# A graph layer on one core: another order in the lead-in, and one normalised tile of four on GpSimd

### Which function is being tuned?

```python
def _L0_gnn_ref(node_feat, edge_index, edge_attr, W1, b1, W2, b2):
    src = edge_index[0]
    dst = edge_index[1]
    msg = jax.nn.relu(node_feat[src] + edge_attr)
    agg = jax.ops.segment_sum(msg, dst, num_segments=node_feat.shape[0])
    h = node_feat + agg
    h = jax.nn.relu(h @ W1 + b1) @ W2 + b2
    return jax.nn.relu(h)
...
x = _layernorm(x + _L0_gnn_ref(x, edge_index, edge_attr_128, L0_gnn_W1, L0_gnn_b1, L0_gnn_W2, L0_gnn_b2), axis=-1)
```

### What was edited?

Groups 1 to 3 are worked in two parts each; the second part of these (one window) is rectified by VectorE alone and summed as one float32 product instead of a high and a low one. TensorE gets more products whose results nobody reads (two at the end of the preparation, a wider `keep_warm`, and one more), transposes group 1's nodes before window 0 is there, and does window 2's transposes later. GpSimd gathers group 0's third window ahead of loading the second edge window; ScalarE instead of VectorE converts window 0's sources. From group 6 on GpSimd normalises one tile of the group six behind after its three gathers, ScalarE the other three; stores and the reuse of `z` wait for both. The per-group statistics have six buffers instead of four. Unlisted parts of the diff are declarations, waits and the calls in the last groups.

```diff
-EB, XB, ZB, YB, SB = 6, 6, 6, 4, 4
-X_FIRST, X_AHEAD = 4, 5
+EB, XB, ZB, YB, SB = 6, 6, 6, 4, 6
+X_FIRST, X_AHEAD = 2, 5
 GATHER_AHEAD = 3
-ACT_TILES = 2
+ACT_TILES, Y_BEHIND = 3, 6
+LAST_ACT_TILES = 2
 EA_FIRST, EA_AHEAD = 1, 5
-PARTS = {0: [slice(0, 2), slice(2, 3)], 1: [slice(1, 3), slice(0, 1)]}
+PARTS = {0: [slice(0, 2), slice(2, 3)], 1: [slice(1, 3), slice(0, 1)], 2: [slice(0, 2), slice(2, 3)], 3: [slice(0, 2), slice(2, 3)]}
+WHOLE = {1: 0, 2: 1, 3: 2}
...
             start_first_gather(nc, x, 1, c)
-            for i, k in enumerate(ORDER[:2]):
-                pool.wait_ge(start_ready, i + 1)
-                start_window(nc, pairs, k, c)
+            pool.wait_ge(start_ready, 1)
+            start_window(nc, pairs, ORDER[0], c)
             start_first_gather(nc, x, 2, c)
+            pool.wait_ge(start_ready, 2)
+            start_window(nc, pairs, ORDER[1], c)
...
             nc.tensor.matmul(sums_ps, ones_col[:, :], violations[:, :], start=True, stop=True).then_inc(flags_summed, 1)
+            for columns in (256, 128):
+                nc.tensor.matmul(prep_ps[1][:, 0:columns], ident[:, :], c["x_sb"][:, 0, :, :].rearrange("p t d -> p (t d)")[:, 0:columns],
+                                 start=True, stop=True)
...
         def _(pool):
+            def normalize(g, ts):
+
+                pool.wait_ge(shift_ready, g + 1)
+                if g >= YB:
+                    pool.wait_ge(out_stored[g % YB], (g // YB) * 16)
+                for t in ts:
+                    last = nc.gpsimd.tensor_scalar(y[:, g % YB, t, :], z[:, g % ZB, t, :], rstd[:, g % SB, t:t + 1],
+                                                   shift[:, g % SB, t:t + 1], ALU.mult, ALU.add)
+                last.then_inc(y_pool_ready, 1)
+
             pool.wait_ge(c["start_ready"], K)
...
             start_gather(nc, x, 1, 2, c["first_loaded"][2], c)
-            pool.wait_ge(last_src_ready, 1)
+            pool.wait_ge(c["src_of_ready"], 3)
             start_gather(nc, x, 1, 0, c["first_loaded"][3], c)
-            for g in range(2, GROUPS):
+            for g in (2, 3):
+                for i, ks in enumerate(parts(g, c)):
+                    for k in range(ks.start, ks.stop):
+                        start_gather(nc, x, g, k, c["first_loaded"][2 * g + i], c)
+            for g in range(4, GROUPS):
                 back = g - GATHER_AHEAD
...
                     start_gather(nc, x, g, k, xsrc_loaded[g % EB], c)
-
-            for g, first in ((LAST - 2, 0), (LAST - 1, ACT_TILES)):
-                pool.wait_ge(shift_ready, g + 1)
-                pool.wait_ge(out_stored[g % YB], (g // YB) * 16)
-                for t in range(first, T):
-                    last = nc.gpsimd.tensor_scalar(y[:, g % YB, t, :], z[:, g % ZB, t, :], rstd[:, g % SB, t:t + 1],
-                                                   shift[:, g % SB, t:t + 1], ALU.mult, ALU.add)
-                last.then_inc(y_pool_ready, 1)
+                if inside(g - Y_BEHIND):
+                    normalize(g - Y_BEHIND, range(ACT_TILES, T))
+            for g in range(GROUPS - Y_BEHIND, LAST - 2):
+                normalize(g, range(ACT_TILES, T))
+            normalize(LAST - 2, range(T))
+            normalize(LAST - 1, range(LAST_ACT_TILES, T))
...
                     edge_attr_there(g)
-                if g < 2:
+                if g < 4:
                     dve.wait_ge(c["first_loaded"][2 * g + i], 16 * (ks.stop - ks.start))
                 else:
-                    dve.wait_ge(xsrc_loaded[g % EB], loads_to(g % EB, g, 2, c))
+                    dve.wait_ge(xsrc_loaded[g % EB], loads_to(g % EB, g, 4, c))
                 nc.vector.tensor_tensor(pre_msg[:, g % EB, ks, :], pre_msg[:, g % EB, ks, :], x_src[:, g % EB, ks, :],
...
                 ks = parts(g, c)[i]
-                dve.wait_ge(msg_hi_ready, parts_to(g, c) + i + 1)
+                dve.wait_ge(msg_hi_ready, halves_to(g, c) + i + 1)
                 nc.vector.scalar_tensor_tensor(msg_lo[:, g % EB, ks, :], pre_msg[:, g % EB, ks, :], 0.0,
                                                msg_hi[:, g % EB, ks, :].bitcast(FP32), ALU.max, ALU.subtract).then_inc(msg_lo_ready, 1)
+
+            def whole_part(g):
+
+                ks = parts(g, c)[1]
+                dve.wait_ge(sum_ready, parts_to(g, c) + 2)
+                nc.vector.tensor_scalar(msg_whole[:, WHOLE[g], :], pre_msg[:, g % EB, ks.start, :], 0.0, None,
+                                        ALU.max).then_inc(msg_lo_ready, 1)
...
             add_edge_attr(0, 0)
+            add_edge_attr(0, 1)
             select_first(nc, 0, c)
...
             low_part(0, 0)
-            add_edge_attr(0, 1)
             low_part(0, 1)
-            target_nodes(nc, dve, 1, dst_ps[1], c).then_inc(targets_ready, 1)
-            dve.wait_ge(c["src_T_ready"], K)
-            nc.vector.tensor_copy(src_of[:, :, 0], src_ps[0]).then_inc(last_src_ready, 1)
-            target_nodes(nc, dve, 2, dst_ps[2], c).then_inc(targets_ready, 1)
-            target_nodes(nc, dve, 0, dst_ps[0], c).then_inc(targets_ready, 1)
+            for k in ORDER:
+                target_nodes(nc, dve, k, dst_ps[k], c).then_inc(targets_ready, 1)
             dve.wait_ge(targets_ready, K)
...
             add_edge_attr(1, 1)
-            low_part(1, 1)
+            whole_part(1)
             select(2)
-            add_edge_attr(2)
             add_bias(0)
-            low_part(2)
+            add_edge_attr(2, 0)
             add_x(0)
+            low_part(2, 0)
+            add_edge_attr(2, 1)
+            whole_part(2)
+            select(3)
             statistics(0)
-            select(3)
             aggregate(0)
-            add_edge_attr(3)
-            for g in range(1, LAST):
+            add_edge_attr(3, 0)
+            add_bias(1)
+            low_part(3, 0)
+            add_edge_attr(3, 1)
+            whole_part(3)
+            add_x(1)
+            statistics(1)
+            select(4)
+            aggregate(1)
+            add_edge_attr(4)
+            for g in range(2, LAST):
                 add_bias(g)
...
             high_part(0, 0)
+            high_part(0, 1)
             source_nodes(2)
-            high_part(0, 1)
             copy_hT(0)
+            source_nodes(0)
             hidden(0, 0)
...
             hidden(0, 1)
-            high_part(1, 1)
             copy_hT(1)
-            high_part(2)
-            for g in range(1, LAST):
+            hidden(1, 0)
+            high_part(2, 0)
+            hidden(1, 1)
+            copy_hT(2)
+            hidden(2, 0)
+            high_part(3, 0)
+            hidden(2, 1)
+            deviation(0)
+            copy_hT(3)
+            high_part(4)
+            for g in range(3, LAST):
                 for h in range(HC):
...
                     copy_hT(g + 1)
-                for t in range(T):
+                for t in range(ACT_TILES):
                     if inside(g - 3):
...
                         final = i == len(parts(g, c)) - 1 and k == ks.stop - 1
+                        if g in WHOLE and i == 1:
+                            last = nc.tensor.matmul(sum_bank(g)[:, 0:n, p0:p1], msg_whole[:, WHOLE[g], :], cols.bitcast(FP32),
+                                                    start=False, stop=final, skip_group_check=True)
+                            continue
                         for part in (msg_hi, msg_lo):
...
-            for k in ORDER[:2]:
-                turn_window(nc, pe, k, src_ps[k], dst_ps[k], c)
+            turn_window(nc, pe, 1, src_ps[1], dst_ps[1], c)
             pe.wait_ge(c["weights_loaded"], 16 * (3 + HC))
-            keep_warm(nc, 128, c["prep_ps"][1], c)
+            keep_warm(nc, 192, c["prep_ps"][1], c)
             pe.wait_ge(msg_hi_ready, 1)
...
             sum_first(msg_hi, 1)
+            turn_window(nc, pe, 2, src_ps[2], dst_ps[2], c)
             pe.wait_ge(msg_lo_ready, 1)
...
             sum_first(msg_lo, 2, final=True).then_inc(hT_summed, 1)
+            turn_x(1)
             pe.wait_ge(c["starts_row_ready"], 1)
+            keep_warm(nc, 256, c["prep_ps"][0], c)
             turn_window(nc, pe, 0, src_ps[0], dst_ps[0], c)
-            turn_x(1)
             pe.wait_ge(c["src_of_ready"], 2)
-            pe.wait_ge(last_src_ready, 1)
             hidden_sum(0)
             pe.wait_ge(targets_ready, K)
+            output_sum(0, 0)
+            output_sum(0, 1)
             turn_x(2)
-            output_sum(0, 0)
             sum_messages(1, 0)
-            output_sum(0, 1)
+            sum_messages(1, 1)
+            pe.wait_ge(c["src_of_ready"], 3)
             turn_x(3)
-            sum_messages(1, 1)
-            for g in range(1, GROUPS):
+            for g in (1, 2):
+                hidden_sum(g)
+                output_sum(g, 0)
+                sum_messages(g + 1)
+                output_sum(g, 1)
+            for g in range(3, GROUPS):
                 hidden_sum(g)
                 if inside(g + 1):
-                    if g + 1 not in bank_of:
```

(27 more changed lines are left out.)

### What does the profiler show before the change?

One profiled execution on the slowest core, in us unless ns is written; L12 is line 12 of the kernel. 1 busy time (PEld: TensorE's weight loads), 2 busy tenths in 40 slices (PEclk: granted clock), 3 DMA queues, 4 the chain that ended last, 5 costly groups with the idle time before them and its releaser, 6 DMA issues.

```text
span 476.0 us, 9910 instructions
## 1 busy us (share of the span) xinstructions
PE 460.2 (97%) x2957; PEld 358.4 (75%) x2957; DVE 411.9 (87%) x1526; ACT 410.3 (86%) x882; POOL 326.1 (69%) x314
## 2 busy tenths in 40 slices
PE   5899999999999999999999999999999999999993
PEld 3577778787787877778787777878778787777873
DVE  6398989889898898989889898888989889898985
ACT  2269898998989999898998989999898999989885
POOL 6677776767767766766767667667766767677612
PEclk9799999999999999999999999999999999999999
DMA  5655666666766667666666667676666666666622
GB/s 130 198 146 182 203 204 201 201 198 200 200 202 211 187 203 201 200 206 198 203 195 201 196 201 215 188 205 198 194 210 199 207 194 199 197 194 210 191 79 103
DMA packets 81850, 91.02 MB, mean 191 GB/s; under 512 B 13617, under 2 KB 52276, under 8 KB 81796
## 3 DMA queue, kind: packets, MB, share of 16 engines
q1 hardware_dynamic: 71762, 70.87, 46.9%
q0 software_dynamic: 9760, 19.52, 16.4%
q10 hardware_dynamic: 274, 0.00, 0.0%
HBM read 64.74 MB, written 25.60 MB: 190 GB/s over the span
## 4 chain that ended last, share of the span: by engine, by line
PE 94%; DMA 1%; DVE 1%; POOL 1%; issue 1%; ACT 0%; ACTq 0%; POOLq 0%
PE h_ps L785 37%; PE h1T_ps L777 35%; PE hT_ps L761 13%; PE hT_ps L743 9%; DMA window<-in_pairs_dram,window_start_i 1%; DMA first_pairs<-in_pairs_dram 1%; POOL x_src L113 1%; POOL window L105 0%; DVE stats L560 0%; PE prep_ps L743 0%; PE prep_ps L761 0%; DVE z L553 0%; DVE h L541 0%; DVE mean_var L569 0%; ACTq L433 0%
## 5 line engine op out<-in xcount | busy, mean ns | idle before, releaser
L99 POOL DMA_INDIRECT x_src<-in_x_dram,src_of x290 | 314.6, 1085 | 127.6 <-ACT hT L661 63.1
L785 PE MATMUL h_ps<-w_sb,h1T 128*128 128x128 f32 x1564 | 193.7, 277 | 0.1
L777 PE MATMUL h1T_ps<-hT,w_sb 128*128 128x512 f32 x392 | 185.5, 596 | 0.7 <-ACT hT L661 0.7
L785 PEld LDWEIGHTS h_ps<-w_sb,h1T 128*128 128x128 f32 x1564 | 182.5, 192 | 0.6 <-ACT h1T L667 0.6
L686 ACT ACTIVATE y<-z,shift,rstd 128x128 f32<-128x128 f32 x383 | 165.5, 481 | 0.8 <-DVE shift L580 0.7
L667 ACT ACTIVATE h1T<-h1T_ps,b_sb 128x512 f32<-128x512 f32 x196 | 134.5, 686 | 27.3 <-PE h1T_ps L777 23.7
L541 DVE TENSOR_TENSOR h<-h_ps,b_sb 128x512 f32<-128x512 f32 x98 | 67.7, 691 | 49.2 <-PE h_ps L785 49.1
L777 PEld LDWEIGHTS h1T_ps<-hT,w_sb 128*128 128x128 f32 x392 | 67.5, 192 | 48.0 <-issue 46.9
L560 DVE BATCH_NORM_STATS2 stats<-z 128x6 f32<-128x128 f32 x391 | 85.3, 281 | 0.1
L743 PEld LDWEIGHTS hT_ps<-ident,x_sb 128*128 128x128 f32 (+1 forms) x375 | 46.9, 141 | 49.6 <-issue 49.6
L661 ACT ACTIVATE hT<-hT_ps 128x512 f32<-128x512 f32 (+1 forms) x95 | 56.6, 596 | 20.1 <-PE hT_ps L761 18.8
(11 more groups left out here) (103 smaller groups left out, 117.1 us busy)
## 6 DMA issues: line engine op xcount, KB each, us to landing
x_sb<-in_x_dram SPq DMA_DIRECT2D x97, 256.0 KB
out_dram<-y SPq DMA_DIRECT2D x97, 256.0 KB
pre_msg<-in_edge_attr_dram SPq DMA_DIRECT2D x293, 64.0 KB, 2.1
x_src<-in_x_dram,src_of POOLq DMA_INDIRECT x290, 3.2
w_sb<-in_w_dram SPq DMA_DIRECT2D x2, 128.0 KB
x_sb<-in_x_dram SPq DMA_DIRECT2D x1, 168.0 KB
out_dram<-y SPq DMA_DIRECT2D x1, 168.0 KB
dst_rows<-in_dst_dram SPq DMA_DIRECT2D x1, 97.7 KB
```

The source lines that it names most:

```text
L99: nc.gpsimd.indirect_dma_start(out=c["x_src"][:, g % EB, k, :], out_offset=None, in_=x, in_offset=bass.IndirectOffsetOnAxis(ap=c["src_of"] ...
L777: nc.tensor.matmul(h1T_ps[h][:, 0:n, 0:p], w1_sb[:, h * 128:(h + 1) * 128], hT[:, 0:n, 0:p], start=True, stop=True).then_inc(h1_summed, 1)
L785: last = nc.tensor.matmul(h2_ps[g % 2][0:p, t, :], h1T[:, h, t, 0:p], w2_sb[:, h, :], start=(h == 0 and t == 0), stop=(h == HC - 1), skip_ ...
```

### How long did it take before?

| | |
|---|---|
| median of 3 runs | 478.52 us (476.29 to 478.70) |
| profiled execution, its own time / span | 477.72 / 476.0 us |
| TensorE (PE) busy | 460.2 us, 97% |
| VectorE (DVE) busy | 411.9 us, 87% |
| ScalarE (ACT) busy | 410.3 us, 86% |
| GpSimd (POOL) busy | 326.1 us, 69% |
| chain that ended last | PE 94%, no other above 1% |

### What did the forecast say?

The prediction took TensorE to bound the kernel from about 24 us on. A lead-in gain of 1.46 plus about 0.6 us, cut to about 1.3 us by the gathers, with the tail unchanged, gave 477.2 us, range 475.0 to 482.0.

### What happened to the run time?

The edit hardly moved the run time (+0.43%).

| kernel | median us (lowest to highest) | against before, 95% interval |
|---|---|---|
| before | 477.89 (476.29 to 478.70, 21 runs) | |
| changed | 479.66 (477.63 to 487.82, 21 runs) | 1.0043 [1.0027, 1.0059] |

The change makes the kernel slower by 0.43%, about 2.1 us, and its times scatter more (two disturbed runs, 485.42 and 487.82 us, are left out of the ratio). The profiled execution of the changed kernel took 477.55 us, less than any of its 21 timed runs; the trace of a more ordinary one (479.09 us) comes with the experiments.

What follows compares the result with a forecast made beforehand.

Steps and rivals of the forecast that it cites:

- TensorE bounds the steady part, so less work on ScalarE gives nothing: Between 200 and 300 us TensorE is always busy, 4.61 us a group; taking one ScalarE normalisation of four gives nothing by itself.
- The lead-in gets its clock back and 2 us, of which 1.3 us stay: Lead-in: full clock 1.46 us, earlier start and shorter chain about 0.6 us; group 4's gathers cut this to about 1.3 us.
- 0.5 us behind the last landing and 0.7 us more: Group 4's last gather lands at 31.8 us, VectorE adds at 32.30 us; perhaps another 0.7 us before TensorE needs the messages.
- just fits: GpSimd per group: gathers and gaps 4.16 us, with a 0.505 us normalisation 4.66 against 4.61 us; less stretched gathers make room.
- The gathers have some lead: GpSimd's gathers run ahead of their use, by about 3 us (an estimate), helping the added normalisation fit.
- The strongest way to slower: GpSimd pays another 0.1 us gap, sets a 4.76 us pace, uses up its lead: 9.5 us more, 488 us; slower by over 0.5% 0.25.

Runs made afterwards that it cites:

- the new lead-in alone: The changed kernel with the steady normalisation given back to ScalarE (four tiles of four), the changed lead-in kept; 477.32 us, 0.9988 of before.
- the normalisation alone: The kernel before, its lead-in untouched, with one normalisation of four on GpSimd six groups behind; 478.64 us, 1.0019 of before.

### Why was the prediction wrong?

**Main cause.** The normalisation moved to GpSimd, stretched by VectorE, fills the time that GpSimd had left, so the gathers lose their lead over VectorE and a late one reaches TensorE. Between 100 and 400 us GpSimd needs 2.88 us of gathers, 0.925 us of normalisation and 0.775 us of gaps, 4.58 of TensorE's 4.61 us a group. The last gather of a group then starts 3.2 to 3.6 us ahead of VectorE's addition, where it was 6.3 us before the change (159.37 against 165.66 us), and a landing takes some 3 us. Shown by parts: with the new lead-in alone the kernel took 477.32 us (0.9988 of before), with the normalisation alone 478.64 us (1.0019), with both, on the same chip, 480.25 us (1.0062); and the whole change with one of GpSimd's three gathers replaced by a plain load of other rows on another queue took 478.26 us (0.9998).

**TensorE bounds the steady part, so less work on ScalarE gives nothing.** Right. ScalarE fell from 91 to 82% between 200 and 300 us, and the period stayed 4.61 us.

**The lead-in gets its clock back and 2 us, of which 1.3 us stay.** Right in mechanism, mis-sized. Group 0's first layer took 1.91 us instead of 3.44 (though in a second trace of the old lead-in, that of the normalisation alone, it took 2.76), and group 1's began 1.70 us earlier. The gathers of group 4 then take most of it back, as argued, and more: the last one starts 0.78 us later than before (29.39 against 28.61 us). The main part starts later for every engine: ScalarE's first operation comes at 10.60 us before the change, with the new lead-in at 11.27 us, and without the two unread products at the end of the preparation at 10.78 us. What stays is 0.6 us, the 0.12% of the lead-in alone. (The forecast's own terms, 0.5 us behind the last landing and 0.7 us more, make 1.2 and not 1.3.) That the lead-in alone came to 477.32 us, next to the forecast of 477.2 us for the whole change, is in part luck: the forecast took too large a gain off a start of 478.52 us, 0.6 us above the median of 21 runs.

**GpSimd "just fits".** This is the step that failed. The normalisation was put at 0.505 us, the mean of six in the tail of the kernel before. In the steady part it took 0.925 us, because it meets VectorE's operations: 64 of 65 ended 0.23 to 0.32 us behind VectorE's `z`, and the shortest of the trace took 0.44 us. The gathers did get faster, as expected (1.085 to 0.967 us), and the sum did land just under 4.61 us. But the conclusion from "it fits" to "no loss" was wrong. The Trainium skill (SBUF — State Buffer, Who interferes with whom) says that a VectorE operation with both inputs in SBUF and a GpSimd operation that reads SBUF exclude each other, the later one blocking until the first has ended; by that, the trace agrees for the normalisation at 209.11 us, which began 0.20 us behind a `z`, with its two inputs in SBUF, and outlasted it. The one at 204.36 us began 0.16 us ahead of its `z`, while VectorE's `msg_lo`, also with two inputs in SBUF, was running, and still ended behind the `z`; why the `z` came first there, no run shows.

**"The gathers have some lead."** They had some 3.1 us beyond a median landing (6.3 less 3.2), and lost it in the first groups: in the trace of the normalisation alone VectorE waits 0.67 us for a gather already at 54.87 us. With a lead of 3.2 to 3.6 us a late gather reaches TensorE. In an ordinary execution of the changed kernel VectorE waited 21 times for gathers between 40 and 455 us. TensorE lost 2.07 us behind group 4, most of it in two steps of 0.74 and 0.73 us, each where one of a gather's sixteen pieces came about 2 us late beside a 16 KB instruction load. Such late pieces come without the normalisation too: in the trace of the new lead-in without the normalisation and without the two unread products one came 2.06 us behind the other fifteen, 5.43 us after the gather's start, and cost nothing, as the lead there was 6.3 us. In the kernels where GpSimd had idle time, 0.00 to 0.17 us were lost behind group 4.

**The strongest way to slower.** It named GpSimd, but as a pace-setter at 4.76 us and 488 us. GpSimd does not run slower than TensorE by a steady amount; it runs level with it, and the loss comes in a few steps. Its normalisation ends right behind VectorE's `z` in nearly every group; that this is what keeps it level is argued and not tested.

**What stays open.** The two parts alone sum to +0.07%, together they cost 0.43 to 0.62%; a lead-in that brings TensorE nearer to the gathers would do that, but the steps differ from execution to execution (0.33 and 2.07 us in two traces of the change) and no run separates it. Releasing the gathers 2.8 us later, with all four tiles on ScalarE, left 3.70 us between a group's last gather and its addition and cost nothing measurable (477.14 us, 0.9993 [0.9975, 1.0010]). But in the trace of it no group's last gather whose landing is recorded landed later than 4.07 us after its start between 50 and 440 us, so it does not show that a late gather would cost nothing with so short a lead. The kernel with one gather less has both a long lead (7.5 us) and idle time, and can't tell the two apart. How much of the loss is the missing lead and how much the missing idle time is not settled, and why a piece comes some 2 us late beside an instruction load is not shown.

### What carries over to other kernels?

Cost an operation that is moved to GpSimd by what it takes beside a busy VectorE, not by what it takes in the tail: here 0.925 us and not 0.505. An engine that issues transfers and comes out just under the period may have lost its lead, as here, and a transfer that is late by 2 us then goes through to the engine that sets the end. Taking work from an engine that isn't the bound (ScalarE at 91%) pays for none of this.

### What did the runs show of the hardware?

- A normalisation of 128x128 on GpSimd took from 0.444 to 1.138 us in one trace (median 0.792); between 100 and 400 us 64 of 65 ended 0.23 to 0.32 us after VectorE's `z`.
- A gather of 128 rows can be held up by an instruction load: with 15 of 16 pieces there, the last came 2.0 to 2.2 us later in three of the steps, with a 16 KB load of 0.9 to 1.0 us beginning within 0.2 us of that moment. There are 23 such packets in an execution, and most cost nothing. The Trainium skill (DMA: Bandwidth & Descriptors, Why a DMA increments its semaphore by 16 and not by 1) says that only the full 16 means that all data have landed; by that, one late piece holds the whole gather, and the trace agrees.
- With two unread products at the end of the preparation TensorE's half-clock stretch (granted clock 0.50) was over before group 0's first layer, which took 1.91 us in each of five traces; in the one trace without them it reached into that layer (2.40 us). Against the kernel before, the times with and without them were 0.9988 and 0.9984.
